# The bias of the first feed-forward matmul: added by an accumulating DMA, or by a matmul into the same PSUM group

## What was changed

The accumulating DMA of each tile, its scaled row and its wait (`z_set`) go. `mm1` ends each chunk's accumulation with one more matmul, a 128 x 128 block whose first three rows are ones against three bf16 rows that sum to b_syn / SC1; the rows of b_syn and of b_out lie side by side in one tile. VectorE splits b_syn / SC1 into three bf16 parts ahead of the ternary weights, SyncE writes them to DRAM and reads them back as rows, and the first chunk's last matmul waits for them. The counts wait for the eviction (`z_evac`).

```diff
-            eng.dma_start(bcol[:, :], b_out.rearrange("(p j) -> p j", j=4)).then_inc(sm["bcol_in"], 16)
+            eng.dma_start(bcol[:, 0:16], b_syn.rearrange("(p j) -> p j", j=16)).then_inc(sm["bcol_in"], 16)
+            eng.dma_start(bcol[:, 16:20], b_out.rearrange("(p j) -> p j", j=4)).then_inc(sm["bcol_in"], 16)
...
-            eng.wait_ge(sm["bz_set"], 1)
-            eng.dma_start(bz_row.rearrange("(o n) -> o n", o=1), bz).then_inc(sm["bz_out"], 16)
-            eng.wait_ge(sm["bpart_set"], 3)
-            for r in range(3):
-                eng.dma_start(b_rows[r, :].rearrange("(p j) -> p j", j=4), bpart[:, r, :]).then_inc(sm["brow_out"], 16)
-            eng.wait_ge(sm["brow_out"], 48)
-            eng.wait_ge(sm["bones_set"], 2)
-            eng.dma_start(brow[0:3, :], b_rows).then_inc(sm["orow_in"], 16)
+            for n, (lo, j, first) in enumerate(((0, 16, 0), (16, 4, N))):
+                eng.wait_ge(sm["bpart_set"], 3 * n + 3)
+                for r in range(3):
+                    eng.dma_start(b_rows[r, first:first + j * P].rearrange("(p j) -> p j", j=j), bpart[:, r, lo:lo + j])\
+                        .then_inc(sm["brow_out"], 16)
+                eng.wait_ge(sm["brow_out"], 48 * (n + 1))
+                eng.wait_ge(sm["bones_set"], 2)
+                eng.dma_start(brow[0:3, first:first + j * P], b_rows[:, first:first + j * P]).then_inc(sm["orow_in" if n else "brow_in"], 16)
...
-                        mm = pe.matmul(zP[:, c * CW:(c + 1) * CW], part[:, g % 2, k, :], T1[:, k, c * CW:(c + 1) * CW],
-                                       start=(n == 0 and k == 0), stop=(n == 1 and k == KD - 1))
-                mm.then_inc(sm["z_ps"], 1)
+                        pe.matmul(zP[:, c * CW:(c + 1) * CW], part[:, g % 2, k, :], T1[:, k, c * CW:(c + 1) * CW],
+                                  start=(n == 0 and k == 0), stop=False)
+                if g == 0 and c == 0:
+                    pe.wait_ge(sm["bones_set"], 3)
+                    pe.wait_ge(sm["brow_in"], 16)
+                pe.matmul(zP[:, c * CW:(c + 1) * CW], bones[:, :], brow[:, c * CW:(c + 1) * CW],
+                          start=False, stop=True).then_inc(sm["z_ps"], 1)
...
-                    act.wait_ge(sm["z_set"], 16 * (g + 1))
+                    act.wait_ge(sm["z_evac"], 4 * g + 4)
...
-            def add_bias(f, i):
-                g = f * NT + i
-                if (f, i) == (0, 0):
-                    pool.wait_ge(sm["bz_out"], 16)
-                pool.wait_ge(sm["z_evac"], 4 * g + 4)
-                pool.dma_start(Z[:, g % ZR, :], bz_row.partition_broadcast(P), accum_op=ALU.add).then_inc(sm["z_set"], 16)
...
-                    do(add_bias, f, s, 1)
                     if f == 0 and s == 0:
-                        pool.wait_ge(sm["scales_set"], 1)
-                        pool.tensor_scalar(bz, bsyn[0:1, :], SH[0:1, :], None, ALU.mult).then_inc(sm["bz_set"], 1)
...
-                bias_parts(RC2)
+                bias_parts(16, 20, RC2, 3)
...
-                dve.wait_ge(sm["z_set"], 16 * (g + 1))
+                dve.wait_ge(sm["z_evac"], 4 * g + 4)
...
             link(dve.tensor_scalar(SC1, S1, 1.0 / XSCALE, None, ALU.mult))
+            link(dve.reciprocal(RC1, SC1))
+            dve.wait_ge(sm["bcol_in"], 32)
+            bias_parts(0, 16, RC1, 0)
             x_lo(0, 0)
```

More of the change, by code:

```diff
@@ L176, in program @@
         flags, flagsT = carve(32), carve(32)
-        bz = arena[0:1, taken[0] - 64 - 13 * NC - 4 * D:taken[0] - 64 - 13 * NC]
         taken[0] = 0
@@ L213, in program @@
         bo = carve(D)
-        brow = sb("brow", [P, D], BF16)
+        brow = sb("brow", [P, N + D], BF16)
         bones = sb("bones", [P, P], BF16)
-        bcol = sb("bcol", [P, 4], F32)
-        bpart = sb("bpart", [P, 3, 4], BF16)
-        btmp = sb("btmp", [P, 8], F32)
+        bcol = sb("bcol", [P, 20], F32)
+        bpart = sb("bpart", [P, 3, 20], BF16)
+        btmp = sb("btmp", [P, 32], F32)
         flagi = sb("flagi", [P, 1], I32)
@@ L258, in program @@
         SC1, THR, NTHR, S1, S2, SH, SC2, SIG, T0 = (sc[:, i:i + 1] for i in range(9))
-        RC2, ZSC = sc[:, 26:27], sc[:, 27:28]
-        b_rows = nc.dram_tensor("b_rows", (3, D), BF16, kind="Internal").ap()
-        bz_row = nc.dram_tensor("bz_row", (N,), F32, kind="Internal").ap()
+        RC1, RC2, ZSC = sc[:, 25:26], sc[:, 26:27], sc[:, 27:28]
+        b_rows = nc.dram_tensor("b_rows", (3, N + D), BF16, kind="Internal").ap()
         names = ("vec_in x_first x_in0 x_in1 x_in2 x_in3 w1_in0 w1_in1 w1_in2 w1_in3 w2_in0 w2_in1 w2_in2 w2_in3 "
                  "ones_set ident_set consts_set abs_done sum_ps sum_read tern_done sq_done scales_set search_set "
-                 "bz_set bz_out z_set orow_in bcol_in bpart_set brow_out bones_set "
+                 "brow_in orow_in bcol_in bpart_set brow_out bones_set "
                  "stats1 xn_done rstd1 xT_ps xT_hi xT_lo z_ps z_evac upd cnt below_set ok_set ok_sum ok_read "
@@ L572, in mm2 @@
                 if c == 3:
-                    pe.wait_ge(sm["bones_set"], 3)
                     pe.wait_ge(sm["orow_in"], 16)
-                    mm = pe.matmul(o, bones[:, :], brow[:, :], start=False, stop=True)
+                    mm = pe.matmul(o, bones[:, :], brow[:, N:N + D], start=False, stop=True)
                 mm.then_inc(sm["mm2"], 1)
@@ L1152, in scale_of, with bias_parts @@
                 link(dve.tensor_scalar(NTHR, THR, -1.0, None, ALU.mult))
[L1154 to L1159, removed]
+            def bias_parts(lo, hi, inverse, done):
+                v = [bpart[:, r, lo:hi] for r in range(3)]
+                u, w = btmp[:, 0:hi - lo], btmp[:, 16:16 + hi - lo]
+                link(dve.tensor_scalar(u, bcol[:, lo:hi], inverse, None, ALU.mult))
                 dve.tensor_copy(v[0], u).then_inc(sm["bpart_set"], 1)
-                dve.wait_ge(sm["bpart_set"], 1)
+                dve.wait_ge(sm["bpart_set"], done + 1)
                 link(dve.tensor_tensor(w, u, v[0], ALU.subtract))
                 dve.tensor_copy(v[1], w).then_inc(sm["bpart_set"], 1)
-                dve.wait_ge(sm["bpart_set"], 2)
+                dve.wait_ge(sm["bpart_set"], done + 2)
                 dve.tensor_tensor(v[2], w, v[1], ALU.subtract).then_inc(sm["bpart_set"], 1)
```

## The computation

```python
z = x_flat @ ternary_quant(W_syn).T + b_syn        # 2048 x 2048
k = max(1, int(N * (1.0 - TARGET_SPARSITY)))       # 204 of 2048 are kept
topv, _ = jax.lax.top_k(z, k)
thresh = topv[:, -1:]
hidden = jnp.where(z >= thresh, jax.nn.relu(z), 0.0)
out = hidden @ ternary_quant(W_out).T + b_out
...
return layernorm(x + out, gamma, beta)
```

## Where the time went without the edit

| | before |
|---|---|
| time, median of 3 runs | 1215.25 us (1213.76 to 1215.74) |
| time of the profiled execution / its span | 1215.25 us / 1213.4 us |
| TensorE (PE) busy | 1068.6 us, 88% |
| VectorE (DVE) busy | 903.2 us, 74% |
| ScalarE (ACT) busy | 803.9 us, 66% |
| GpSimd (POOL) busy | 396.3 us, 33% |
| granted TensorE clock, mean share of full speed | 0.961 |
| accumulating DMAs of the bias: count, size each, median issue to landing | 32, 1024 KB, 8.0 us |

### One profiled run, no edit

How to read it: one execution, slowest core, us unless ns; L and a number is a source line. 1 busy time by engine, 2 the same in 40 slices (tenths; PEclk the granted TensorE clock), 3 DMA queues, 4 the chain that set the end, 5 groups by cost and what they waited for, 6 DMA issues and landing times. The chain is left out here.

```text
span 1213.4 us, 17882 instructions
## 1 busy us (share of the span) xinstructions
PE 1068.6 (88%) x5862; PEld 480.6 (40%) x5862; DVE 903.2 (74%) x2223; ACT 803.9 (66%) x1193; POOL 396.3 (33%) x421
## 2 busy tenths in 40 slices
PE   0677899997888889999999789999999799998886
PEld 0233455554444333232244333332344345554443
DVE  4868899999985787885243888885324889999893
ACT  5378988898744446567714346666746988989762
POOL 1311254444553143100220242102121125544456
PEclk9888899999999889999999889999999899999998
DMA  9444333323000221210000221210043533344000
GB/s 367 125 87 97 70 70 70 57 55 83 4 2 1 52 70 46 54 36 2 1 1 22 64 71 34 54 36 2 1 72 72 100 62 67 83 88 88 18 18 36
DMA packets 26314, 70.96 MB, mean 58 GB/s; under 512 B 5332, under 2 KB 7767, under 8 KB 21463
## 3 DMA queue, kind: packets, MB, share of 16 engines
q0 software_dynamic: 5376, 35.13, 15.3%
q1 hardware_dynamic: 20824, 34.51, 8.9%
HBM read 52.70 MB, written 4.21 MB: 47 GB/s over the span
## 5 line engine op out<-in xcount | busy, mean ns | idle before, releaser
L832 ACT ACTIVATE arena<-arena,X 128x2048 int8<-128x2048 f32 x154 | 307.9, 2006 | 16.8 <-issue 8.8
L891 ACT ACTIVATE arena<-zP,asc 128x512 f32<-128x512 f32 (+3 forms) x384 | 200.6, 582 | 109.1 <-PE zP L679 78.6
L522 PE MATMUL zP<-T,arena 128*128 128x512 f16 x1024 | 250.8, 396 | 0.0
L570 PE MATMUL oP<-T,arena 128*128 128x512 f16 x832 | 199.0, 383 | 0.9 <-DVE arena L1405 0.9
L522 PEld LDWEIGHTS zP<-T,arena 128*128 128x128 f16 x1024 | 103.9, 102 | 127.1 <-issue 19.2
L788 ACT ACTIVATE arena<-zP,sc 128x512 f32<-128x512 f32 x128 | 87.0, 686 | 71.6 <-PE zP L522 71.4
L675 PE MATMUL zP<-arena 98*128 98x512 f16 (+3 forms) x384 | 111.1, 336 | 2.8 <-DMA arena<-arena 1.9
L570 PEld LDWEIGHTS oP<-T,arena 128*128 128x128 f16 x832 | 81.4, 99 | 79.9 <-issue 5.6
L1091 POOL TENSOR_TENSOR arena<-arena 128x512 f32<-128x512 f32 x16 | 20.3, 1270 | 247.3 <-DVE arena L1545 247.3
L654 PE MATMUL hP<-arena 96*128 96x512 f16 (+3 forms) x256 | 84.2, 352 | 15.6 <-DVE mx L1515 12.2
L1515 DVE CUSTOM_DVE_ANT_0 scored<-hP,causal 128x128 bf16<-128x128 f32 (+3 forms) x170 | 80.7, 485 | 19.6 <-PE hP L654 18.4
(11 more groups left out here) (207 smaller groups left out, 1841.4 us busy)
## 6 DMA issues: line engine op xcount, KB each, us to landing
arena<-bz_row POOLq DMA_DIRECT2D x32, 1024.0 KB, 8.0
arena<-arena SPq DMA_DIRECT2D x168, 64.0 KB, 2.0
arena<-in_w_synT SPq DMA_DIRECT2D x4, 1024.0 KB, 8.0
arena<-in_w_outT SPq DMA_DIRECT2D x4, 1024.0 KB, 15.0
out_dram<-x_sb SPq DMA_DIRECT2D x16, 256.0 KB, 2.0
x_sb<-in_x SPq DMA_DIRECT2D x3, 1024.0 KB, 13.9
arena<-in_w_o SPq DMA_DIRECT2D x2, 1024.0 KB, 5.1
arena<-arena POOLq DMA_DIRECT2D x24, 64.0 KB, 1.9
```

The lines of the kernel that those rows point to most:

```text
L522: mm = pe.matmul(zP[:, c * CW:(c + 1) * CW], part[:, g % 2, k, :], T1[:, k, c * CW:(c + 1) * CW], start=(n == 0 and k == 0), stop=(n == 1 ...
L570: mm = pe.matmul(o, part[:, k, :], T2[:, k, :], start=(c == 0 and n == 0 and k == 0), stop=False)
L832: act.activation(junk[:, counted[0] % 2, :], Z[:, g % ZR, :], ACT.Sign, bias=X[:, 2, k:k + 1], accum_out=S[:, k:k + 1]).then_inc(sm["cnt"], 1)
L891: act.activation(PT[:, m // 4 % 2, h, q0:512], colP[m % 3][:, q0:512], ACT.Exp, scale=asc[:, g, 10:11]).then_inc(sm["exp_done"], 1)
```

## A guess before measuring

The prediction took TensorE to bound the full feed-forward slots: +18 us for bias matmuls, -8 us for the DMA loop, -2 us net at the start, so +8 us to 1223, then 1221.5 us for further slack; range 1211 to 1230.

## Timing with the edit

Run time went up by 0.55%.

The kernel became slower: 1223.42 us (1222.74 to 1225.31, 4 runs) against 1215.49 us of the kernel before on the same chip, a ratio of 1.0055 with a 95% interval of 1.0033 to 1.0079, so +6.7 us (4.0 to 9.6). The ratio draws on 21 runs of the kernel after (1218.09 to 1227.22 us), which is why it gives less than the two medians, +7.9 us. The profiled executions have spans of 1220.5 and 1213.4 us, +7.1 us.

A forecast was written before the change was run, and what follows sets the result against it.

The forecast's parts named there:

- Full slots can't absorb the matmuls, about 12 us: Full slots of both feed-forward parts: TensorE has no slack, 0.86 us more per tile, about seven tiles each, 12 us.
- Between the output projections, 4 us: First five or so tiles of the second feed-forward part, between attention's output projections: TensorE never idle, 4 us more.
- Another 2 us beside these: The few tiles beside those two groups, and tiles at a lower clock: bias matmuls add about 2 us.
- The DMA loop gives back 8 us, 1.5 to 2 in each of four or five slots: Slots of 10.9 us where ScalarE waits for transfers: without the DMA, four or five shrink 1.5 to 2 us, -8 us.
- GpSimd's multiply held VectorE for 5 us, the bias rows take 3 of them back: Start: dropping GpSimd's 5.47 us multiply gives 5 us; late bias rows and small VectorE instructions leave -2 us net.
- more slack in half-filled slots: Half-filled slots: a little further slack moves the forecast from 1223 to 1221.5 us.
- The strongest rival case, 1211 us: Start gives 5 us, five first slots 2.7 us each, half-filled slots hide matmuls: near 1211 us; faster had chance 0.18.

## Looking back

### Why the prediction was right, and where its terms missed

The forecast was 1221.5 us (1211 to 1230), slower; measured were 1223.42 us against 1215.49. In what follows tiles are counted from 0 in each FFN, a slot is the time between the x transposes of two tiles, and a full slot is one late enough for TensorE to work on the first and the second weights in it. **The main cause is what the forecast put first: 128 bias matmuls of 0.22 us on the engine that bounds most of the feed-forward parts.** It was shown from both sides. Matmuls against zeros added to the kernel before, with its accumulating DMA kept, made it 1.40% slower (1.06 to 1.74), 17 us. The kernel after without its bias matmuls was 0.92% faster than before (0.60 to 1.23), 11 us, and since the whole change is 0.55% slower, the matmuls are worth 1.5%, 18 us, there too. (In that kernel's trace 3.15 us of the gain lie in attention and are the clock's, not the change's; whether its other runs have them is not known.) In the traces a full slot of the first FFN is 16.39 us in every kernel without the matmuls and 17.25 in both kernels with them: 0.86 us, four times 0.216.

- "Full slots can't absorb the matmuls, about 12 us": right. Against the trace of the kernel before, the kernel after loses 0.41 + 4.32 + 0.80 us from tile 9 of the first FFN to the start of the second, and from tile 9 of the second FFN to the end 4.12 + 1.27: together 10.9 us. The term was 1 us too large, for the full slots of the second FFN went from about 16.5 to 17.25, only 0.71 to 0.76 us each. The forecast had read 16.54 us busy in 16.54 as no slack. The timelines show what hid in it: behind the same group of four transposes the next matmuls started 0.63 us later in the kernel before, and 0.47 us later in the kernel after (first fence before, second after), as in the full slots of the first FFN before, which take 16.39 us. A matmul's recorded end covers such a hold.

```profile
1022.65 0.63 PE L540 MATMUL hP<-identf,arena 128*128 128x128 f32 x4
1023.28 1.89 PE L570 MATMUL oP<-T,arena 128*128 128x512 f16 x8
```

```profile
1043.22 0.63 PE L543 MATMUL hP<-identf,arena 128*128 128x128 f32 x4
1043.69 1.89 PE L573 MATMUL oP<-T,arena 128*128 128x512 f16 x8
```

- "Between the output projections, 4 us": right, 4.53 us over six tiles, and every slot of 14.21 us became one of 15.07.
- "Another 2 us beside these": too large, and it is why the missed gains below did little harm. Before tile 9 of the first FFN the bias matmuls cost the kernel after next to nothing: without them tile 9 came 7.89 us ahead of before, with them 8.22. Counted from tile 1, which without them started 0.87 us later because the bias rows arrived later (42.20 us against 41.16), they cost 0.54 us in eight slots. VectorE paces the first of these slots. Its chain from one normalization to the next (search step, ternary weights, statistics of the next tile) takes 8.44 us in the kernel after (L1234 is the normalization), which the matmuls of a tile, bias included, just fit into.

```profile
69.28 0.55 DVE L1234 TENSOR_SCALAR arena<-x_sb,ln 128x512 f32<-128x512 f32 x1 [1.07 <-POOL ln L1011]
...
77.72 0.55 DVE L1234 TENSOR_SCALAR arena<-x_sb,ln 128x512 f32<-128x512 f32 x1 [1.07 <-POOL ln L1011]
```

- "The DMA loop gives back 8 us, 1.5 to 2 in each of four or five slots": the mechanism is there, the size was off. Between tiles 2 and 9 the kernel gained 5.5 us, most of it in three slots: 9.88 us became 8.40, 10.94 became 8.45, 13.50 became 12.60. In the kernel before the count that could start only at 74.23 us, when its transfer had landed, held VectorE's search step until 76.36, and the ternary weights and the next tile's normalization (L1243) stood behind that step, and TensorE's transposes of tile 5 behind that:

```profile
76.36 0.17 DVE L1269 TENSOR_SCALAR X<-S 128x5 f32<-128x5 f32 x1 [2.38 <-ACT arena L832]
...
84.37 0.55 DVE L1243 TENSOR_SCALAR arena<-x_sb,ln 128x512 f32<-128x512 f32 x1 [1.08 <-POOL ln L1009]
```

```profile
84.97 1.12 PE L505 MATMUL xP<-identf,arena 128*128 128x128 f32 x4 [3.37 <-DVE arena L1243]
```

That is how ScalarE's wait reached TensorE. The forecast had counted slots on ScalarE, where five starts lie 10.9 us apart, but TensorE's own slots of those tiles were 8.24, 9.88, 10.94, 13.50 and 10.30 us, and only three had anything to give. TensorE waited for the normalization in them, 2.33, 3.37 and 3.12 us ahead of tiles 4, 5 and 6, so its lower clock in this stretch (0.86 against 0.96 in the kernel after) is not what made them long. The attempt to overlap the transfers instead of removing them stayed a partial one: with ScalarE's last eviction of a tile moved ahead of the count tile 9 came 1.52 us earlier, and with the DMA's issue moved ahead in GpSimd's queue as well 1.17 us later than before, since the issue then held up the layer norm. So the loop's full price is known only from taking the DMA away, together with the start: with the DMA gone and no bias matmuls tile 9 came 7.89 us earlier, of which 1.45 were there at tile 1.
- "GpSimd's multiply held VectorE for 5 us, the bias rows take 3 of them back": right. Scaling the row on ScalarE alone let the second tile's transposes start 5.05 us earlier and made the kernel 0.37% faster (0.17 to 0.58). The Trainium skill, "SBUF — State Buffer", section "Who interferes with whom", says that GpSimd and a VectorE instruction in a two-port mode exclude each other for a whole instruction; the trace agrees as to the exclusion, with 5.63 us beside GpSimd's 5.47 and 0.55 us without it, but doesn't show the mode. In the kernel after the gain at this point is 2.32 us, for TensorE waits 2.31 us for the bias rows, until 41.16 us (forecast: about 42). SyncE issued their stores at 27.60 us, after the input loads, and read them back at 39.38; that the loads ahead of them made the stores slow is likely, but no run tests it. Ahead of the ternary weights stand six small VectorE instructions, not seven, and they take 1.2 us, not 1.4.
- The terms gave +8 us, and the forecast then took 1.5 off for more slack in half-filled slots, for which it named no row. Measured were +7.9 us between the medians, +6.7 by the ratio over more runs and +7.1 between the traces. That the sum came so close is in part luck: the cost of the matmuls was put too high by 2 us in the half-filled slots and by 1 in the full ones, the loop's gain by 2.5 us, and the two errors nearly cancel.

The strongest rival case, 1211 us, needed the start to give its whole 5 us, the first slots to fall to 8 us each and the added matmuls to hide in the half-filled slots. The start gave 2.3 us, two slots fell to 8.4, and the matmuls did hide; but none of this touches the full slots, where most of the 17 to 18 us are paid.

What stays open: the traces differ by up to 4 us in the attention part, which the change doesn't touch, for the granted clock falls there in some and not in others, and what decides it no run shows. This noise lies in every comparison of two traces' ends, so that only the parts of the ledger (the table of tile starts), not its sum, can be read to a tenth of a microsecond.

### What to carry to other kernels

Work moved to the bounding engine costs nearly its whole time in each slot that engine fills (0.71 to 0.86 us for four matmuls of 0.216); an accumulating DMA of 1 MB and 8 us off its path cost nothing in the full slots of the first FFN and 0.05 to 0.1 us in those of the second. Look for the price of such a DMA where the pipeline fills, since a transfer in a loop of in-order queues (eviction, issue, transfer, count) reaches the other engines through whatever stands behind the wait; and count the slots to be shortened on the engine that ends the slot, not on the one that shows the wait. A small job on GpSimd can be the costliest part: 1 x 2048 elements took it 5.47 us, and VectorE's next instruction was held for all of it, while ScalarE did them in 2.00 us.

### What the runs showed of the hardware that was not expected

The granted clock can fall behind a wait, need not, and need not cost anything when it does. The kernel before left TensorE idle for 4.84 us ahead of tile 1 of the first FFN, and the six microseconds from 44 to 50 us had a mean granted clock of 0.52, nearly the level of 1.2 GHz. The kernel with ScalarE's last eviction moved ahead of the count is the same up to here and waited 5.16 us, and its clock stayed at 1.00. Timeline row and window of before, then of the other:

```profile
43.86 1.11 PE L505 MATMUL xP<-identf,arena 128*128 128x128 f32 x4 [4.84 <-DVE arena L1243]
```

```profile
44.00:50.00 6.00, 6.00 (x17) 2.62 (x18) 5.45 (x19) 1.28 (x2) 0.00 (x0) 0.52 0.04 2
```

```profile
44.10 1.12 PE L511 MATMUL xP<-identf,arena 128*128 128x128 f32 x4 [5.16 <-DVE arena L1252]
```

```profile
44.00:50.00 6.00, 5.90 (x20) 2.84 (x21) 5.48 (x19) 1.28 (x2) 0.00 (x0) 1.00 0.04 2
```

Tile 2 followed 12.05 us behind tile 1 in both, for TensorE then waited for VectorE again: 1.59 us with the low clock, 2.52 us with the full one. From 56 to 140 us the granted clock is 0.86 before and 0.96 after, which may be one reason why the added matmuls could hide there. The Trainium skill, "TensorE: Matmul & The Clock Gate", section "HAM oscillation — how this bites in real kernels", says that waits between bursts of matmuls make the clock fall again; the trace of the kernel before agrees, by the 0.52 above, and the 1.00 behind a wait of 5.16 us does not. Where TensorE has nothing to spare, a low clock does cost: in attention it paused for 1.90 of 4 us in the same place of two kernels, the next window had a clock of 0.69 in one and of 1.00 in the other, and the first took 1.7 us longer for the same work.
